# Experts' scan: the two stores of a block move from SP's DMA queue to ACT's

### What is the reference?

```python
y = jax.image.resize(y, (B, C, H, W), method='bilinear')
return y + bias                                   # x becomes x + this: x3
...
t = _to_tokens(x)
t = t + _L1_ffn_ref(_ln_t(t), ...)
# in _L1_ffn_ref
logits = jnp.einsum('bsd,ed->bse', x, gate_w) + gate_b
probs = jax.nn.softmax(logits, axis=1)            # over the tokens
vals, idx = jax.lax.top_k(probs.transpose(0, 2, 1), K)   # 8 tokens of 65,536 for each of 64 experts
...
outputs = outputs.at[jnp.arange(Bn)[:, None], flat_idx].add(weighted)
```

### Which lines change?

SP's loop keeps the wait for `x3` and the two loads, and no store. ACT issues both stores in its own program, right after it has issued the copy of the turned rows of a block's last tile; it waits there for `x3` (made some steps earlier) and for that copy. The final waits for the stores move along. Buffers, sizes, descriptors and all other waits are as before.

```diff
-            def turn_body(turn, more):
+            def turn_body(turn):
                 for half in range(2):
                     st = turn * 2 + half
                     sp.wait_ge(x3_ready, SUP * (st + 1))
-                    if more:
-                        load(st + 2, half)
-                    b = st // (SUPERS // B)
-                    sp.dma_start(d["outflat"][:, bass.ds(b, 1), bass.ds(st % (SUPERS // B) * STOK, STOK)],
-                                 x3[:, half]).then_inc(x3_out[half], 16)
-                    sp.wait_ge(xt_ready, SUP * (st + 1))
-                    sp.dma_start(d["x3t"][bass.ds(st, 1)].rearrange("o (p j) c -> (o p) (j c)", p=128),
-                                 xt[:, half].rearrange("p j q c -> p (j q c)")).then_inc(xt_out[half], 16)
+                    load(st + 2, half)
             with sp.Fori(0, PAIRS - 1) as r:
-                turn_body(r, True)
-            turn_body(PAIRS - 1, False)
...
                     a(xt[:, slot // SUP, slot % SUP].rearrange("p q c -> p (q c)"), pt[slot % 2][:], ACT.Copy
                       ).then_inc(xt_ready, 1)
+                    if slot % SUP == SUP - 1:
+                        st, half = turn * 2 + slot // SUP, slot // SUP
+                        act.wait_ge(x3_ready, t + 1)
+                        act.dma_start(d["outflat"][:, bass.ds(st // (SUPERS // B), 1),
+                                                   bass.ds(st % (SUPERS // B) * STOK, STOK)],
+                                      x3[:, half]).then_inc(x3_out[half], 16)
+                        act.wait_ge(xt_ready, t + 1)
+                        act.dma_start(d["x3t"][bass.ds(st, 1)].rearrange("o (p j) c -> (o p) (j c)", p=128),
+                                      xt[:, half].rearrange("p j q c -> p (j q c)")).then_inc(xt_out[half], 16)
```

More of the change, by code:

```diff
@@ L1327, in turn_body @@
                     sp.wait_ge(x3_ready, SUP * (st + 1))
-                    if more:
-                        load(st + 2, half)
-                    b = st // (SUPERS // B)
-                    sp.dma_start(d["outflat"][:, bass.ds(b, 1), bass.ds(st % (SUPERS // B) * STOK, STOK)],
-                                 x3[:, half]).then_inc(x3_out[half], 16)
-                    sp.wait_ge(xt_ready, SUP * (st + 1))
-                    sp.dma_start(d["x3t"][bass.ds(st, 1)].rearrange("o (p j) c -> (o p) (j c)", p=128),
-                                 xt[:, half].rearrange("p j q c -> p (j q c)")).then_inc(xt_out[half], 16)
-            with sp.Fori(0, PAIRS - 1) as r:
-                turn_body(r, True)
-            turn_body(PAIRS - 1, False)
-            for half in range(2):
-                sp.wait_ge(x3_out[half], 16 * PAIRS)
-                sp.wait_ge(xt_out[half], 16 * PAIRS)
+                    load(st + 2, half)
+            with sp.Fori(0, PAIRS - 1) as r:
+                turn_body(r)
         @block.tensor
@@ L1424, in _ @@
             run_steps(act, TILES, 14, step)
+            for half in range(2):
+                act.wait_ge(x3_out[half], 16 * PAIRS)
+                act.wait_ge(xt_out[half], 16 * PAIRS)
         @block.vector
```

### What does the profiler show before the change?

The page is one execution under the profiler, slowest core; times in us unless marked ns, Lnnn a source line. Parts: engine busy times, 40 slices in busy tenths (PEclk is TensorE's granted clock), DMA queues, the critical chain, the costliest instruction groups (busy, mean ns, idle before and its releaser), DMA issues. The chain is left out here.

```text
span 9731.3 us, 124055 instructions
## 1 busy us (share of the span) xinstructions
PE 8026.8 (82%) x29618; PEld 4681.8 (48%) x29618; DVE 6779.9 (70%) x12500; ACT 6096.2 (63%) x10583; POOL 3268.7 (34%) x2710
## 2 busy tenths in 40 slices
PE   6999999999999998889889698898888888858300
PEld 4555555555555554444444387787633333318200
DVE  4778887888788787998999676476588888861100
ACT  3888888888889887888888511111376676740000
POOL 1333333333333332777777532032000000010356
PEclk9999999999999998999999899999899999975555
DMA  4466666666666666666666401101488888864441
GB/s 142 96 120 110 121 110 117 112 118 115 112 121 112 121 111 180 247 261 278 253 258 277 177 5 68 71 22 50 137 262 262 257 259 259 262 197 122 2 2 1
DMA packets 1202847, 1436.37 MB, mean 148 GB/s; under 512 B 260449, under 2 KB 1114913, under 8 KB 1164897
## 3 DMA queue, kind: packets, MB, share of 16 engines
q1 hardware_dynamic: 1080994, 1431.63, 54.8%
q10 hardware_dynamic: 99072, 0.40, 1.1%
q0 software_dynamic: 22528, 1.44, 0.3%
HBM read 692.40 MB, written 740.32 MB: 147 GB/s over the span
## 5 line engine op out<-in xcount | busy, mean ns | idle before, releaser
L403 POOL TENSOR_TENSOR ap_x_low<-ap_x,ap_x_high 128x512 fp32r<-128x512 f32 x512 | 664.2, 1297 | 2085.1 <-DVE ap_x_high L82 2085.1
L82 DVE CAST ap_x_high<-ap_x 128x512 fp32r<-128x512 f32 x1024 | 763.3, 746 | 217.1 <-PE ap_pq L90 130.3
L90 PE MATMUL ap_pc<-ap_x_low,g_cen_high 128*128 128x512 f32 x1024 | 803.2, 784 | 79.6 <-POOL ap_x_low L415 78.1
L973 POOL TENSOR_TENSOR rn_xr<-rn_xr,rn_xn 128x512 f32<-128x512 f32 x512 | 649.3, 1271 | 419.7 <-DVE rn_xn L884 419.7
L415 POOL TENSOR_TENSOR ap_x_low<-ap_x,ap_x_high 128x512 fp32r<-128x512 f32 x512 | 660.7, 1291 | 60.2 <-DVE ap_x_high L82 60.2
L1788 POOL DMA_INDIRECT ea_xg<-s_x3t,ea_rowi x32 | 29.2, 913 | 1915.4 <-DVE ea_em L1740 1904.1
L1352 PE MATMUL es_pc<-es_x,g_cen 128*128 128x512 f32 x1024 | 607.5, 677 | 65.6 <-DVE es_x L1440 65.6
L767 PE MATMUL rn_pv<-rn_wy,g_VT 128*128 128x256 f32 x2160 | 551.3, 419 | 132.1 <-DVE rn_xn L884 115.2
L968 POOL TENSOR_TENSOR rn_xr<-rn_xr,rn_wy 128x2048 f32<-128x2048 f32 x128 | 580.5, 4569 | 100.7 <-ACT rn_wy L923 100.7
L823 DVE SCALAR_TENSOR_TENSOR rn_pv<-rn_wy,g_bnss,rn_pv 128x256 f32<-128x256 f32 x1088 | 494.7, 489 | 101.0 <-PE rn_pv L767 80.3
L1571 POOL DMA_DIRECT2D out_dram<-ea_new x672 | 361.8, 538 | 601.9 <-issue 553.2
(11 more groups left out here) (240 smaller groups left out, 21228.7 us busy)
## 6 DMA issues: line engine op xcount, KB each, us to landing
rn_wy<-s_wxs SPq DMA_DIRECT2D x34, 4096.0 KB, 15.8
ap_x<-in_x SPq DMA_DIRECT2D x64, 2048.0 KB, 9.1
s_x1s<-ap_x SPq DMA_DIRECT2D x64, 2048.0 KB, 22.0
s_wxs<-ap_wx SPq DMA_DIRECT2D x64, 2048.0 KB, 16.7
rn_xr<-s_x1s SPq DMA_DIRECT2D x32, 4096.0 KB, 12.3
s_rs<-rn_xr SPq DMA_DIRECT2D x32, 4096.0 KB, 11.3
es_rr<-s_rs SPq DMA_DIRECT2D x64, 2048.0 KB, 19.9
out_dram<-es_x SPq DMA_DIRECT2D x64, 2048.0 KB, 12.2
```

What stands on the lines that cost most here:

```text
L82: return eng.tensor_copy(out, x)
L90: m = nc.tensor.matmul(out, w, x, start=(i == 0), stop=(i == len(parts) - 1))
L403: nc.gpsimd.tensor_tensor(by_windows(x1_low, slot), tile_of(x1, slot), by_windows(x1_high, slot), ALU.subtract).then_inc(low1_ready, 1)
L973: t(flat(xr, half)[:, c], flat(xr, half)[:, c], xn[:, u % 4], ALU.add).then_inc(r_ready, 1)
```

### What were the times without the change?

| what | value |
|---|---|
| time, median of 3 runs (range) | 9708.08 us (9697.52 to 9710.33) |
| the profiled execution: its time, its span | 9732.91 us, 9731.3 us |
| the scan: first to last issue of the store of x3, 64 of them | 6990.9 to 8654.4 us of the span |
| in 500 us of the scan (7700 to 8200): busy PE, DVE, ACT | 416.60, 416.52, 352.97 us |
| in the same 500 us: DMA share, rate | 0.86, 256 GB/s |
| load of `rr`, 2048 KB: issue to landing, median of 64 | 19.9 us |
| load of `y2`, 650 KB | 20.6 us |
| store of `x3`, 2048 KB | 12.2 us |
| store of `xt`, 2048 KB | 18.4 us |
| waits of ACT's scaling of the strip for the load of `y2`, 7200 to 8700 us | 144.6 us in 53 waits |

### Faster or slower?

Run time went up by 1.6%.

| kernel | median (range), runs | ratio to the kernel before, 95% interval |
|---|---|---|
| before | 9705.06 us (9697.52 to 9710.33), 4 | |
| changed | 9864.08 us (9851.43 to 9865.39), 4 | 1.0162 (1.0144 to 1.0179) |

The change costs 159 us. In the profiled executions (spans 9731.3 and 9863.7 us) the scan, from the first to the last issue of the store of x3, grew from 1663.5 to 1829.5 us (6980.9 to 8810.4), by 166 us; the phases ahead of it ended 10 us earlier and what follows was 24 us shorter. So the whole loss lies in the scan: a block takes 29.0 us in place of 26.4 (63 intervals between stores).

What follows compares the result with a forecast made beforehand. The prediction took each scan block to be bound by the strip's landing plus about 5 us; 2.5 us net delay times 62 blocks adds 155 us to the time before, giving 9865 us, range 9590 to 10150.

Steps and rivals of the forecast that it cites:

- A block's time is the landing of the strip plus about 5 us: In the scan: strip scaled 20.4 us after the loads' issue, next loads 25.3 us after it; mean block 26.4 us.
- The change leaves the loads where they are and moves the stores ahead: In the scan, loads stay put; stores go out about 5 us after the loads began, x3's store before at 13.9.
- Half the engines' time is taken from the loads for most of their course, 2.5 us net for every strip: In the scan, 4.2 MB of stores run beside the loads; strip 2.5 us later net, 62 blocks, 155 us.
- The loads gain about 2 us, since no tail of an earlier store runs ahead of them: At each scan block's start, loads begin without about 2 us of an earlier store's tail; counted within the net 2.5 us.
- ACT's own issues fit into its wait: In the scan, ACT's issues of the stores, 0.35 us each as on SP, fit into its wait for the strip.
- The other side: the stores fit into the idle time and the loads lose nothing: In the scan, stores use idle DMA time, loads gain 2 us; 130 us saved, ending at 9580 us; chance of faster 0.30.
- The long stores could be favoured over the short runs, 7 us a block: In the scan, DMA engines favouring long stores over the loads' short runs could delay blocks by 7 us, 430 us in all.

### Why was the prediction right, and where it missed?

The main cause of the loss of 159 us: in 22 of 49 blocks read from the trace ACT's stores reached the DMA engines while SP was still issuing the last load of the block, the strip of 650 KB that the loop waits for, and the strip then landed only when the stores were nearly through (the second store 3.7 us behind it in the mean, 11.5 us in the kernel before). ACT waited for the strip in all 22, and such a block took 32.0 us, where the kernel before took 26.4 in the mean. In 7 more blocks ACT waited although the store came behind the strip's issue (29.8 us; the reason is not shown), and 20 blocks without a wait took 25.9. With the stores issued about 4 us later on the same queue, behind the strip, the loss was gone (1.0002 of the time before, 0.9992 to 1.0011).

- *A block's time is the landing of the strip plus about 5 us.* Held where the strip is late: in all 49 blocks the next loads went out 4.9 to 5.1 us after ACT began to scale the strip, but only in the 29 that waited did the strip's landing set when ACT began. It does not hold for an early strip: with the strip issued ahead of the residual in the changed kernel, it landed 7.0 us after its issue, the time fell from 1.0126 to 0.9952 of the time before, and a block still took 24.3 us, so something else bound the loop then.
- *The change leaves the loads where they are and moves the stores ahead.* The loads stayed where they were; the place of the stores was misread, and there this step failed. The prediction took the copy at 8026.30, 4.4 us behind the loads' start, for that of the block's last tile. Four copies follow the start, and this is the second; the two after it in the kernel before are

```profile
8029.41 0.59 ACT L1414 ACTIVATE es_xt<-es_pt 128x512 f32<-128x512 f32 x1
...
8031.40 0.59 ACT L1414 ACTIVATE es_xt<-es_pt 128x512 f32<-128x512 f32 x1
```

  and the last begins 9.5 us behind the start. In the changed kernel the store went out at 9.1 to 12.4 us, so the change moved it ahead by 2 to 5 us and not by 9. About half of the loads' course of some 20 us was over by then.
- *Half the engines' time is taken from the loads for most of their course, 2.5 us net for every strip.* This step failed in its form and met its size: the mean is 29.04 - 26.4 = 2.6 us a block, but as a mixture of 5 us in 29 of 49 blocks and none in 20. What parts the blocks is mainly an order and not an even share: the store at 10.0 us against the end of the strip's issue at 11.3 us in the blocks that waited, 11.7 against 10.5 in the others. The bytes count too: with only an eighth of each store issued that early by ACT, the strip landed 1.0 us later than before. That the total came out 1 us from the forecast is luck of two errors, an issue placed too early and a contention taken as too mild.
- *The loads gain about 2 us, since no tail of an earlier store runs ahead of them.* Held in part, and the 2 us were taken from no row: in the kernel before the earlier stores landed 6.4 us after the next loads had begun (mean of 53 blocks). In the changed kernel the tail was gone only behind a block that waited, where the DMA share was 0.00 as the next loads went out; behind one that did not the stores still ran (418 GB/s from 7609 to 7611 us, with the next loads at 7611.69). The two kinds mostly alternate, and the rows show two reasons. Behind a wait the strip's issue ended 10.5 us after the loads' start, and 11.7 us behind a block without one. And the store moved the other way, 11.6 us behind a wait and 9.4 otherwise: during the wait PE stood still and its granted clock fell to 0.50, and ACT then waited for the slow PE ahead of its copies and its stores. The 20 blocks that began at a clock of 1.00 all had the store ahead of the end of the strip's issue, and took 32.2 us. The prediction has no such step; no run tested it by itself.
- *ACT's own issues fit into its wait.* Held nearly: ACT stood 47.6 us at its issues in 1500 us, and the two edits that keep all of them, the strip issued first and the stores issued later, were faster than and equal to the kernel before.
- *The other side: the stores fit into the idle time and the loads lose nothing.* That is near what the blocks without a wait show, with 25.9 us, and they were 20 of 49; but 0.5 us less than the 26.4 of before is not the 2 us that were to be gained. The time that this way would have ended at, 9580 us, lay below the low end of the stated range, 9590. *The long stores could be favoured over the short runs, 7 us a block.* The longest blocks show such a delay (35.3 us), but whether turns by run are the reason was not shown: stores in runs of 2 KB held ACT for 7.4 us a block and brought the store and the end of the strip's issue within 0.8 us of each other.

On how the queues share, the Trainium skill, "DMA: Bandwidth & Descriptors", section "Queues, rings and completion order", says that each DMA engine goes round the queues that have work for it, a packet at a time. That stores overtake loads issued earlier on another queue agrees with it (11.95 us of wait for a strip whose issue began 8.7 us ahead of the store); the size of a turn no run here shows.

### What carries over to other kernels?

The order on one queue can be a priority: on SP's queue the store of x3 landed 4.8 to 5.0 us behind the strip, the load that closes the loop, in every block of the kernel before (7000 to 8400 us); with the stores on ACT's queue it landed from 6.5 us ahead of it to 5.0 behind. Before moving stores to a second queue, find the transfer that the loop waits for, and either issue it first or let the stores out only when its issue has ended; a few microseconds decide (9.5 against 13.4 us behind the loads' start, 1.0126 against 1.0002). The Trainium skill, "DMA: Bandwidth & Descriptors", section "Issuing engines are not separate DMA queues", says that all issuing engines feed the same 16 DMA engines and that issuing from several saves the issuing engine's time alone. The trace agrees in that two queues were no faster: the DMA engines moved 411 GB/s in a stretch of the changed kernel in which all else waited (from 7577 us) and 434 GB/s in one of the kernel before; and it shows that the order can be lost besides.

### What did the runs show of the hardware?

- Issuing can hold an engine for long, and what stands ahead in the queue matters: SP 12.66 us for a strip of 650 KB behind the residual's 2,048 KB in runs of 512 bytes, but with the two exchanged 0.34 us for the strip and 0.70 us for the residual behind it (medians); ACT 0.34 us for a store of 2,048 KB in runs of 16 KB, but up to 2.75 us for half of one in runs of 2 KB, behind the other half.
- A wait can move an engine's next work by way of the clock: the granted TensorE clock fell to 0.50 (1.2 GHz) while PE stood still, and the store that ACT issues behind PE's results then went out 11.6 us behind the loads' start, where it went out at 9.4 us behind a block without a wait (means of 28 and 20 blocks).
- The same kernel can differ from place to place: the kernel before took 9705 us where the change was first measured and 9560 us on two chips later; its scan, first to last store of x3, was 1663.5 us in the first profile and 1557.6 us (6979.7 to 8537.3) in one of the later. The loss by the change differed too, 159 and 113 us. What makes the difference no run shows.
